# LayerNorm squares on VectorE, the first row maxima one projection tile earlier, and another order of operations in the last closing LayerNorm

**Profiler page.** How to read it: one execution, slowest core, us unless ns; L and a number is a source line. 1 busy time by engine, 2 the same in 40 slices (tenths; PEclk the granted TensorE clock), 3 DMA queues, 4 the chain that set the end, 5 groups by cost and what they waited for, 6 DMA issues and landing times.

```text
span 2231.6 us, 31734 instructions; the slowest of 8 cores (2220.3 to 2231.6 us)
## 1 busy us (share of the span) xinstructions
PE 2015.5 (90%) x10896; PEld 819.0 (37%) x10896; DVE 919.9 (41%) x1290; ACT 928.7 (42%) x1333; POOL 669.2 (30%) x969
## 2 busy tenths in 40 slices
PE   6988889998897887899999999988878999999995
PEld 2432222332343333344444444433323444444442
DVE  1013343413687656322432211785564223434326
ACT  1345667877676545411121120765454111222200
POOL 1021110101264456422131100544574421324203
PEclk9998999999998999999999999999999999999997
DMA  9320010100621200276214520203001893048302
GB/s 209 63 39 1 1 39 1 39 1 2 132 76 25 34 1 2 38 116 113 38 29 76 76 43 7 69 7 53 1 1 20 136 162 63 1 81 156 75 6 75
DMA packets 64872, 117.48 MB, mean 53 GB/s; under 512 B 7356, under 2 KB 9532, under 8 KB 64720
## 3 DMA queue, kind: packets, MB, share of 16 engines
q0 software_dynamic: 46000, 81.80, 23.5%
q1 hardware_dynamic: 18720, 33.65, 4.9%
HBM read 171.70 MB, written 16.78 MB: 84 GB/s over the span
## 4 chain that ended last, share of the span: by engine, by line
PE 76%; ACT 7%; issue 6%; DVE 5%; POOL 4%; DMA 1%; DVEq 0%; SPq 0%; ACTq 0%; POOLq 0%
PE PS L1436 14%; PE PS L1364 13%; PE PS L1366 13%; PE PS L392 5%; PE PS L700 4%; PE PS L372 3%; PE PS L297 3%; PE PS L305 3%; PE PS L922 3%; PE PS L250 2%; PE PS L733 2%; ACT AR L1265 2%; ACT AR L562 2%; PE PS L244 2%; PE PS L1162 1%
## 5 line engine op out<-in xcount | busy, mean ns | idle before, releaser
L1364 PE MATMUL PS<-AR 128*128 128x512 bf16 x1344 | 513.0, 382 | 5.3 <-DVE AR L1491 5.3
L1366 PE MATMUL PS<-AR 128*128 128x512 bf16 x1344 | 512.8, 382 | 0.0
L1436 PE MATMUL PS<-AR 128*128 128x512 bf16 (+1 forms) x1408 | 318.8, 380 | 7.5 <-DVE AR L1491 7.5
L1491 DVE SCALAR_TENSOR_TENSOR AR<-PS,FBIA,AR 128x512 bf16<-128x512 f32 (+1 forms) x176 | 131.9, 750 | 466.3 <-ACT AR L1462 466.3
L562 ACT ACTIVATE AR<-PS 128x1024 bf16<-128x1024 f32 (+1 forms) x320 | 270.2, 905 | 128.1 <-PE PS L372 126.6
L1462 ACT ACTIVATE AR<-PS,FBIA 128x512 bf16<-128x512 f32 (+1 forms) x176 | 120.7, 687 | 472.0 <-PE PS L1366 462.6
L1615 POOL DMA_DIRECT2D AR<-fw1p x172 | 92.7, 546 | 434.6 <-PE PS L1366 389.6
L1265 ACT ACTIVATE AR<-PS 128x1024 bf16<-128x1024 f32 x144 | 144.1, 1001 | 166.0 <-PE PS L1170 164.9
L1436 PEld LDWEIGHTS PS<-AR 128*128 128x128 bf16 (+1 forms) x1408 | 134.0, 97 | 193.8 <-issue 44.8
L1364 PEld LDWEIGHTS PS<-AR 128*128 128x128 bf16 x1344 | 132.3, 98 | 168.1 <-issue 12.1
L1366 PEld LDWEIGHTS PS<-AR 128*128 128x128 bf16 x1344 | 132.3, 98 | 160.0 <-issue 3.9
(11 more groups left out here) (144 smaller groups left out, 2632.1 us busy)
## 6 DMA issues: line engine op xcount, KB each, us to landing
AR<-fw1p POOLq DMA_DIRECT2D x172, 256.0 KB, 5.3
AR<-fw POOLq DMA_DIRECT2D x42, 256.0 KB, 6.8
XT<-xt SPq DMA_DIRECT2D x32, 256.0 KB, 7.7
xin_spill<-XT SPq DMA_DIRECT2D x32, 256.0 KB, 3.8
AR<-rot SPq DMA_DIRECT2D x32, 256.0 KB, 5.0
XT<-xin_spill POOLq DMA_DIRECT2D x32, 256.0 KB, 8.3
out_xt<-XT SPq DMA_DIRECT2D x32, 256.0 KB, 2.3
AR<-wkvT POOLq DMA_DIRECT2D x16, 256.0 KB, 13.4
```

The source lines that it names most:

```text
L1364: pe.matmul(out=bank(e, ch, 0, 512, 0, hcs), lhsT=e.w1(c, 0)[:, dc * 128:dc * 128 + hcs], rhs=e.h2n(ch, dc), start=(dc == 0), stop=(dc == ...
L1366: i = pe.matmul(out=bank(e, 2 + ch, 0, 512, 0, hcs), lhsT=e.w1(c, 1)[:, dc * 128:dc * 128 + hcs], rhs=e.h2n(ch, dc), start=(dc == 0), stop ...
L1436: i = pe.matmul(out=bank(e, 4 + j % 2), lhsT=e.w2(c)[0:HCS[c], j % 8 * 128:j % 8 * 128 + 128], rhs=e.u(c)[0:HCS[c], j // 8 * 512:j // 8 * ...
L1491: dve.scalar_tensor_tensor(out=e.u(c)[0:hcs, ch * 512:(ch + 1) * 512], in0=bank(e, ch, 0, 512, 0, hcs), scalar=e.B1A(l, c)[0:hcs, 0:1], in ...
```

**Timings so far.**

| | before |
|---|---|
| time, median of 3 runs | 2234.8 us (2234.67 to 2237.86) |
| profiled execution: time | 2233.12 us |
| profiled execution: span of the slowest core | 2231.6 us |
| mean granted TensorE clock, cores | 0.964 to 0.972 |
| TensorE (PE) busy | 2015.5 us, 90% |
| VectorE (DVE) busy | 919.9 us, 41% |
| ScalarE (ACT) busy | 928.7 us, 42% |
| GpSimd (POOL) busy | 669.2 us, 30% |

**Computes.**

```python
def reference(x, ...):                      # x: (8, 2048, 1024)
    x = layernorm(x + causal_attention(x))  # 16 heads of 64
    r = x
    for l in range(2):                      # two layers
        q, k, v = split(shift_token(x) @ wqkv[l])      # 8 heads of 64
        q, k = rotary_xpos(l2norm(q) * qs[l], l2norm(k) * ks[l])
        x = x + local_attention(q, k, v) @ wo[l]       # window 512, looks one window back
        h = shift_token(x)
        h = (h - mean(h)) / sqrt(var(h) + 1e-5) * lg[l] + lb[l]
        a, g = split(h @ w1[l] + b1[l])
        x = x + (a * gelu(g)) @ w2[l] + b2[l]
    return layernorm(r + x)                 # (x - mean) / sqrt(var + 1e-5)
```

**Patch.** It does three things. (1) The squares of chunks 0 and 1 of the local attention's LayerNorm go from GpSimd to VectorE, one attention step later and behind that step's maxima. (2) The v matmuls of the last projection chunk are spread over three tiles, where they took four; the maxima of the first pair begin at projection tile 27 where they began at 28, and the row transposition with its copy by ScalarE goes into tile 31 of the projection. The banks of the units are dealt out accordingly. (3) In the last chunk of the closing LayerNorm, VectorE (five tiles) and GpSimd (three) add -mean first, as soon as the mean is known, and multiply by 1/std after; -mean/std is no longer computed there, and VectorE scales tile 7 too. In chunk 2 the scales of VectorE take two slots of four, where they took three slots.

```diff
@@ v_part
     if c == 3:
-        return range(8 * t, 8 * t + 8) if t < 4 else range(0)
+        return range(32 * min(3, t) // 3, 32 * min(3, t + 1) // 3)
@@ act_proj
+        for u in early_units(k):
+            act_unit(act, e, l, u)
     act_p_rn(act, e, l, 31)
@@ unit_bank, unit_before
-    return 6 if j < 4 or j % 2 else 2
+    return 6 if j < 5 or j % 2 == 0 else 2
...
-    return j - 2 if j > 4 else j - 1 if 0 < j < 4 else None
+    return j - 2 if j > 5 else j - 1 if 0 < j < 5 else None
@@ early_units
-    return max_units(0)[k - 28:k - 27] if k > 27 else []
+    return max_units(0)[k - 27:k - 26] if k > 26 else []
@@ pe_attention
-    pe_unit(pe, e, l, ("row", 0, 0, 0))
@@ dve_attention
         for u in UNITS[s][1]:
             dve_unit(dve, e, l, u)
+        c, dcs = casts_at(*FSTEPS[s - 1]) if s > 0 else (0, ())
+        for dc in dcs:
+            fa_square(dve, e, l, c, dc)
@@ act_attention
-    act_unit(act, e, l, ("row", 0, 0, 0))
@@ pool_attention
             fa_cast(pool, e, l, c, dc)
-            fa_square(pool, e, l, c, dc)
@@ dve_mlp
-            if j > 12:
-                for dc in range(3 * (j - 13), min(8, 3 * (j - 12))):
+            if j in (13, 14):
+                for dc in range(4 * (j - 13), 4 * (j - 12)):
                     dve_z_scale(dve, e, 2, dc)
     if (l, hh) == (1, 1):
         dve_z_rows(dve, e, 3, 0)
-        for dc in range(DC):
-            if dc == 1:
-                dve_z_nmr(dve, e, 3)
-            dve_z_scale(dve, e, 3, dc)
-            if dc > 0 and dc % 2 == 0:
-                z_shift(dve, e, 3, dc - 1)
-        z_shift(dve, e, 3, 7)
+        for dc in range(5):
+            z_center(dve, e, dc, "z_centered")
+        for dc in range(5):
+            z_last(dve, e, dc, "z_centered", "z_late")
+        z_last(dve, e, 7, "z_centered2", "z_late")
...
+def z_center(eng, e, dc, name):
+    g = e.g
+    x = xs(e, dc, 1536)
+    eng.wait_ge(*g.on("z_mean", 3))
+    eng.tensor_tensor(out=x, in0=x, in1=e.ZV(3)[1], op=ALU.add).then_inc(*g.done(name, dc))
+
+
+def z_last(eng, e, dc, centered, name):
+    g = e.g
+    x = xs(e, dc, 1536)
+    eng.wait_ge(*g.on(centered, dc))
+    eng.wait_ge(*g.on("z_rstd", 3))
+    eng.tensor_tensor(out=x, in0=x, in1=e.ZV(3)[0], op=ALU.mult).then_inc(*g.done(name, dc))
@@ pool_mlp
-        for dc in range(0, DC, 2):
-            z_shift(pool, e, 3, dc)
+        for dc in (7, 5, 6):
+            z_center(pool, e, dc, "z_centered2")
+        for dc in (5, 6):
+            z_last(pool, e, dc, "z_centered2", "z_out3")
```

More of the change, by code:

```diff
@@ L1602, in z_shift @@
     eng.wait_ge(*g.on("z_nmr", c))
-    eng.tensor_tensor(out=x, in0=x, in1=e.ZV(c)[1], op=ALU.add).then_inc(
-        *(g.done("z_late", dc) if c == 3 and dc % 2 else g.done("z_out", c, dc)))
+    eng.tensor_tensor(out=x, in0=x, in1=e.ZV(c)[1], op=ALU.add).then_inc(*g.done("z_out", c, dc))
+def z_center(eng, e, dc, name):
[9 more added lines that the diff above has]
+    eng.tensor_tensor(out=x, in0=x, in1=e.ZV(3)[0], op=ALU.mult).then_inc(*g.done(name, dc))
 def pool_x_acc(pool, e, c, dc):
@@ L1714, in sp_store @@
     g = e.g
-    sp.wait_ge(*(g.on("z_late", dc) if c == 3 and dc % 2 else g.on("z_out", c, dc)))
+    if c < 3:
+        sp.wait_ge(*g.on("z_out", c, dc))
+    else:
+        sp.wait_ge(*g.on("z_out3" if dc in (5, 6) else "z_late", dc))
     sp.dma_start(out=e.out_d[dc * 128:(dc + 1) * 128, c * 512:(c + 1) * 512], in_=xs(e, dc, c * 512)).then_inc(
```

**Effect.** The edit saved 1.2% of the run time.

The kernel takes 2210.2 us after the change, 2236.3 us before it (medians of all executions). The ratio is 0.9883 with a 95% interval of 0.9864 to 0.9903, so it is faster by 26 us, give or take 4.

A forecast was written before the change was run, and what follows sets the result against it. The prediction took TensorE to bound the kernel nearly everywhere, so gains come only where it waits or has finished. Squares 20, first maxima 7 and closing LayerNorm 4.5 us sum to 31.5 us, giving 2203 us; predicted 2204 us, range 2190 to 2219.

The forecast's parts named there:

- main cause: Attention of both layers: squares leaving GpSimd's queue shorten TensorE's wait for the mask, 10 us per layer, 20 in all.
- discount: Attention: at most 16.6 us per layer taken as 10, since VectorE's squares bring some gain back as waits for a maximum.
- term for the first maxima: Border of projection and attention: row transposition's 2.5 us wait and copy lie under projection's last work; 3.5 us per layer, 7 in all.
- slower case: Cast steps and tiles 27 to 31: VectorE's queue becomes the limit, late squares hold maxima back; 2243 us, slower 0.05.
- term for the closing LayerNorm: Kernel's end: six operations remain behind 1/std, about 0.9 us each; VectorE ends some 4.5 us sooner.
- a better clock against smaller waits: Whole kernel: smaller waits may take back gain, a less waiting TensorE may keep its clock; set against each other, no size.

**Why the prediction was right, and where its sum was off.**

The forecast was 2204 us, from a sum of three terms, 31.5 us; measured was 2210.2 us, faster by 26 us, inside the range of 2190 to 2219 us. The direction and the main cause held, and one of the three terms carried nearly all.

The main cause is that the squares left GpSimd's queue. The forecast gave 10 us per layer for it, because TensorE waits less for GpSimd's mask. With the change, the attention from its first score to the first matmul of the MLP takes 195.6 us in the first layer and 196.0 in the second, against 205.6 and 206.4 before. With the squares alone put back on GpSimd, and all else as changed, it took 206.3 and 206.1 us and the kernel 2228.7 us: the attention loses the gain again, 10.6 and 10.2 us. TensorE's wait for GpSimd's mask fell from 17.9 to 5.0 us in the first layer.

The size of that term came out right, in part by luck: its reason covers only a part of the discount. The forecast cut 16.6 us of moved work to 10 because VectorE, it said, would pay for the squares and hold back the row maxima. It did: behind the squares of the first layer TensorE waited 0.8 and 0.7 us for maxima where it had not waited before, and 3.6 us in place of 3.0 for the rows of the later windows. The squares took VectorE 0.72 us each in the second group of eight, where the forecast had 0.43. The forecast did not have the rest of the discount, which is the slack between GpSimd and TensorE: the product with v comes two steps after its exp, so the first three steps with casts take the same time before and after (1.87, 1.88 and 2.4 us in the first such pair), while GpSimd falls behind unseen. Only the last steps of a pair with casts and the pair behind it stretched, up to 6.87 us where 2.09 us are enough. That the slack is what cut 16.6 us to a mask wait shorter by 12.9 us is read from the timelines; no run changed the slack.

What VectorE's squares cost in sum stays open. With seven of the eight squares left out altogether, the two attentions took 391.9 us, against 391.6 with all of them. But the two steps of the first layer in which TensorE had waited for the maxima fell by 0.67 and 2.24 us, the second with a granted clock of 1.00 where it had been 0.61, while others grew, one of them by 1.03 us because a small maximum now fell beside an operation of GpSimd and took 1.22 in place of 0.20 us. So the equal sums do not show that the squares are free.

The term for the first maxima was too large: 7 us forecast, about 1 us found. With the maxima and the row transposition put back, the two layers took 309.7 and 307.2 us from the first projection matmul to the MLP, with them moved 308.3 and 307.1 us, and the kernel 2210 us either way. The step that failed is "that wait and the copy behind it lie under the projection's last work". The 2.5 us wait was real and fell to 0.77 us, and the first score did come 1.6 us sooner in the first layer, 0.5 us in the second. But the border is bound by VectorE, whose work there is unchanged: from the first of these maxima to the row transposition of the second pair, TensorE waited 8.5 us for VectorE before and 8.2 us after in the first layer, and the first attention steps wait for what VectorE still has queued. The timeline of the kernel after at that border (start us, duration us; L823 and L803 belong to the last projection tiles, L1164 is the first score, L997 and L949 are maxima of the next pair on VectorE and TensorE):

```profile
705.72 0.75 DVE L823 SCALAR_TENSOR_TENSOR AR<-PS,FBIA,AR 128x512 f32<-128x512 f32 x1
...
706.61 0.61 PE L1164 MATMUL PS<-AR 64*128 64x512 bf16 x2 [1.29 <-DVE AR L823]
...
708.97 0.89 DVE L803 SCALAR_TENSOR_TENSOR AR<-AR 128x512 bf16<-128x512 f32 x1 [1.30 <-POOL AR L842]
...
709.78 1.01 DVE L997 TENSOR_REDUCE AR<-PS 128x2 f32<-128x256 f32 x2
...
710.34 0.50 PE L949 MATMUL PS<-AR 64*128 64x384 bf16 x2 [1.60 <-DVE AR L997]
```

TensorE now waits 1.29 us for the last projection tile and 1.60 us for the next maximum, where it had waited for neither by more than 0.5 us. From the first exp to the second it takes 4.49 us, against 3.37 before. The forecast named this risk for its slower case, but did not take it out of the likely one.

The term for the closing LayerNorm was too large as well: 4.5 us forecast, 1.1 us found (from the last w2 matmul to the end of the span 26.8 us before, 25.7 after). And what the forecast named, an earlier end of VectorE's work, did not happen: VectorE ended 21.1 us after the start of the last w2 matmul before and after. The 1.1 us lie behind its last operation, where the stores remain (5.7 us before, 4.5 after, medians of the cores); why they became shorter stays open. The forecast counted operations behind 1/std and priced each at about 0.9 us. The stretch from 1/std to VectorE's end did shrink, from 12.5 to 9.7 us, but 1/std came 11.4 us after the start of that matmul, where it had come after 8.6. Two things were missed. First, the same part packs the scales of the chunk ahead into two slots of four, and the second four took 5.69 us on VectorE while GpSimd shifted, so the last sum began 3.96 us after the start of the last w2 matmul, where it had begun 0.61 us after it; with the three slots put back the stretch to the end of the span fell from 25.7 to 24.65 us. Second, VectorE's centerings took 1.53 us each, not 0.9, because GpSimd worked beside them; with all eight tiles on VectorE, sixteen operations took 9.7 us where eleven beside GpSimd had taken 11.25, and the stretch fell to 23.15 us.

The slower case did not come: in the first layer no attention step from the third pair on is longer than before; two of the first four, at the border, are. The forecast set a better clock against smaller waits and gave it no term. It was a part of the squares' gain: in the pairs with casts and the four pairs around them the granted TensorE clock stood at its lower level (1.2 GHz) for 6.8 us of each layer before, 1.7 us after, and 6.8 us again with the squares put back on GpSimd (medians of the cores). At half speed a stretch costs at most half its length, so by estimate at most 2.6 us of the 10 are the clock's. The stages add up to 23.7 us, the difference of the median cores; the 26 us from the ratio of the times are uncertain by 4.

**What to carry to other kernels.**

Work taken off a helper engine pays only by what its backlog exceeds the slack to its consumer; read that from the few steps that are stretched, not from the moved microseconds. A run that takes work away and leaves the sum unchanged has not shown that the work was free: look at the single steps. Before one wait is moved away, see which engine the stage around it is bound by: here VectorE's unchanged work gave TensorE other waits in place of the one removed. And splitting elementwise work with two operands in SBUF between VectorE and GpSimd can be slower than leaving all of it to VectorE, so time the pair side by side, and not each alone.

**What the runs showed of the hardware.**

VectorE's addition or multiplication of two f32 128x512 operands in SBUF took 0.61 us from one to the next with GpSimd idle (8 in 4.90 us), and 1.53 us beside GpSimd's operations of the same kind (5 in 7.64 us), which took 1.7 us each there, against 1.27 us in the median of the 28 shifts of the kernel before. The same held for the bf16 squares: 0.41 us at the least, 0.72 us in the mean of the second cast stage, 1.53 us at the most. A VectorE maximum of two 128x8 operands in SBUF took 0.20 us in the median. In the seven cases on the slowest core after the change in which it began while a GpSimd operation on two operands had over 0.7 us left, it took 0.83 to 1.18 us and ended 0.05 us behind that operation; where it began 0.09 us ahead of one (at 851.51 us), it took 0.20 us. VectorE's sum with one operand in PSUM took 0.74 us beside GpSimd's shifts (at 2185.12 us) and 0.75 us elsewhere, so it was not slowed.

The Trainium skill, page "SBUF — State Buffer", section "Who interferes with whom", says that a VectorE instruction with two SBUF inputs contends with a GpSimd instruction that reads SBUF, and that issue order decides which of the two blocks. The traces agree: VectorE's small maximum waited for a GpSimd operation that had begun before it, and not for one that began after it; beside GpSimd, VectorE's five operations came at GpSimd's pace (1.53 against 1.7 us), alone at 0.61 us.
